# Layer 0's qkv and up products in plain fp32 from directly loaded weights, in an eight-core transformer kernel

## Chip, cores and metric

The kernel runs on 8 cores of one Trainium2 chip; every core works on its own 4 of the 32 batch rows and the cores exchange nothing. The metric is the device time in microseconds (us) of the slowest core; less is better. Engines are named as in the profile: PE (TensorE), DVE (VectorE), ACT (ScalarE), POOL (GpSimd), SP (the queue that issues the transfers).

## The reference

`x` is 32 x 128 x 144 (32 samples, 128 tokens, 144 channels), `cond` is 32 x 144. Four stages follow one another, each on the result of the last:

```
mod = silu(c) @ w_mod + b_mod          # shift, scale, gate for attention and MLP
# layers 0, 2, 3: a block with 16 heads of 9 channels
xn  = ln(x) * (1 + sc_msa) + sh_msa
q, k, v = split(xn @ w_qkv + b_qkv)    # 144 -> 432
q, k = ln(q, g_q), ln(k, g_k)          # layer 0 only, over the 9 channels of a head
x = x + g_msa * (softmax(q k^T / 3) v @ w_proj + b_proj)
xn2 = ln(x) * (1 + sc_mlp) + sh_mlp
x = x + g_mlp * (gelu(xn2 @ w1 + b1) @ w2 + b2)      # 144 -> 576 -> 144
# layer 3: four experts instead, the two best of each token, softmax of their gate logits
# layer 1: a rotation
U, _ = qr(P)                           # P is 144 x 64, the same for all samples
R = expm(A(silu(cond) @ W.T + b))      # 64 x 64 skew, one for each sample
x = x + ((x U) R - x U) U^T
```

## The kernel before

**Order.** A function `order()` gives each step (a *stage* with its indices) a number, its place; a planner simulates the engines with a table of costs and makes of it one static list for each engine, which that engine works through in order. Where the planner sees TensorE without work it puts in a *hum*: a matmul of a constant 128 x 128 bf16 tile into an idle PSUM bank (L1807), which nobody reads. The number of hums is fixed when the kernel is built; PE executes all of them, whether it is late or not.

**Two chains before layer 2.** Layer 0 of the 4 samples (attention sample by sample, MLP in 2 groups of 2 samples) runs interleaved with layer 1's preparation. That is a blocked QR in 8 steps t of 8 columns: `fl` (a copy of the panel to `s_EL`, L1666), eight `fk` on DVE (L1684, L1687, L1693, L1697), small products on PE with copies on DVE (`s_US` L1705 and others), and so on to the next `fl`; behind the last step come `fs` (`s_SN`, `s_PW`) and `pu` (L2057 to L2059), the factor of U. The matrix exponentials go beside it. With `pu` done the rotation can run: `ru` (L1958, L1959, 2 plain fp32 matmuls of 256 columns), `rz`, `rr` (L1968), `rw`, `rv` (L1975), `re`. Then layer 2's attention begins.

**A split product.** fp32 activations and weights of the qkv and up products are each held as a rounded part and a rest, both fp32r. `mm_split` (L1793) makes four fp32r matmuls of them: high by high, low by high, high by low, and one whose rows hold both parts of the last 16 channels and the bias. What it needs:

- weights: `wd` (SP, `in_main` and `in_mains` into the staging tiles SG, SGS), `wc` (DVE, layer 0's q and k columns centred over each head), `wt` (ACT casts, L1083 and L1084), `wl` (DVE rests, L1403 and L1404). Layer 0 has five pieces: 3 x 144 columns (q, k, v), and 577 + 63 for up; layers 2 and 3 have 432 columns and pieces of 577.
- activations: `xt` (PE transposes), `xe` (modulation into FA), `xs` (ACT casts L1099 and L1101, DVE rests L1436 and L1438) for attention, one per pair of samples; `mxt`, `mxe` (into FM), `mxs` (ACT casts, DVE L1542 and L1544) for the MLP, one per group.
- `qkv` is one mm_split of 432 columns per sample, `up` five of 256 columns per group; `ue` is the gelu of a chunk (ACT, L1208), `dn` the way down (L1943, 10 matmuls of 144 columns), `de` and `madd` add it to x.

There is one FA and one FM: `xe` of the next pair waits for the `xs` that read the tile. WF[2], the up weights of layer 2, is the same tile as WF[0], so its casts wait for layer 0's last up. ACT's table of functions is exchanged between softmax (L1158) and gelu (L1208).

## Time and profile before

| | |
|---|---|
| time, median of 3 runs | 339.64 us (339.08 to 339.75) |
| time of the profiled execution | 339.85 us |
| its span, slowest core (core 6) | 338.0 us |
| span of the fastest core (core 4) | 328.7 us |
| busy on core 6: PE, DVE, ACT, POOL | 314.6, 206.3, 155.8, 77.4 us |
| mean granted TensorE clock, core 6 and core 4 | 0.939 and 0.968 |

The span is from a core's first instruction to its last; the execution's own time is 1.85 us more. A busy PE includes the hums. A granted clock of 1.00 is 2.4 GHz, 0.50 is the other level, 1.2 GHz.

### The profile page before, as it was taken

How to read it: one execution, taken by the hardware profiler on the slowest of the kernel's cores; microseconds unless marked ns; L12 is line 12 of the kernel's file. 1: busy time of each engine (PE TensorE's matmuls, PEld its weight loads, DVE VectorE, ACT ScalarE, POOL GpSimd, SP SyncE). 2: the span in 40 equal slices, each digit the busy share in tenths (PEclk: the TensorE clock that was granted, in tenths of full speed). 3: DMA queues.
4: the chain of work that ended last, by engine and by line, in shares of the span. 5: the costliest groups of instructions: out<-in, count | busy, mean ns of one | idle time of the engine just before them, and what ended most of it. 6: DMA issues, size and time to landing. Idle time of an engine off the chain costs nothing.

```text
span 338.0 us, 9056 instructions; the slowest of 8 cores (328.7 to 338.0 us)
## 1 busy us (share of the span) xinstructions
PE 314.6 (93%) x3674; PEld 271.6 (80%) x3674; DVE 206.3 (61%) x761; ACT 155.8 (46%) x360; POOL 77.4 (23%) x103
## 2 busy tenths in 40 slices
PE   2999999998999987999999899999999999899994
PEld 2695977987787976888878787889988878799994
DVE  2556853679859898858557877723565385433621
...
PEclk9999987699769999799999989999996997999999
...
GB/s 104 209 171 188 154 90 38 43 2 2 0 2 65 3 3 3 0 3 2 51 122 185 143 59 2 0 2 3 3 2 2 0 2 2 1 2 2 17 2 17
DMA packets 9993, 14.37 MB, mean 43 GB/s; under 512 B 2418, under 2 KB 6349, under 8 KB 9824
## 3 DMA queue, kind: packets, MB, share of 16 engines
...
q14 instruction: 12, 0.10, 0.1%
...
## 4 chain that ended last, share of the span: by engine, by line
PE 62%; DVE 18%; issue 11%; ACT 5%; POOL 2%; DMA 1%; SPq 1%; POOLq 0%; DVEq 0%; ACTq 0%
PE p_S L1807 18%; PE p_B L1793 7%; PE p_B L1943 5%; DVE s_MX L1480 4%; PE p_B L1799 3%; PE p_B L1898 3%; PE p_B L2068 3%; DVE s_PH L1684 2%; PE p_B L1807 2%; DVE s_TM L1693 2%; DVE s_RC L1687 2%; DVE s_EL L1697 2%; PE p_B L1815 1%; PE p_B L1816 1%; PE p_B L1873 1%
## 5 line engine op out<-in xcount | busy, mean ns | idle before, releaser
L1807 PE MATMUL p_S<-s_eye 128*128 128x128 bf16 x1218 | 87.4, 235 | 7.8 <-DMA s_eye<-in_eye 6.5
L1807 PEld LDWEIGHTS p_S<-s_eye 128*128 128x128 bf16 x1218 | 80.6, 107 | 13.1 <-DMA s_eye<-in_eye 6.5
L1480 DVE TENSOR_REDUCE s_MX<-p_S 128x4 f32<-128x512 f32 x48 | 31.0, 684 | 1.9 <-PE p_S L1861 1.6
L1208 ACT ACTIVATE s_H<-p_B,s_pC 128x256 f32<-128x256 f32 (+1 forms) x49 | 22.4, 478 | 16.1 <-PE p_B L1793 15.7
L1943 PE MATMUL p_B<-s_pC,s_H 128*128 128x144 f32 (+1 forms) x220 | 29.1, 288 | 0.0
L1158 ACT ACTIVATE s_Pm<-p_S 128x1024 f32<-128x1024 f32 x24 | 24.1, 1024 | 9.2 <-PE p_S L1889 9.2
L1943 PEld LDWEIGHTS p_B<-s_pC,s_H 128*128 128x128 f32 (+1 forms) x220 | 27.5, 190 | 0.6 <-issue 0.3
L1036 POOL TENSOR_TENSOR s_IS<-s_RC,s_halfp 64x6 f32<-64x6 f32 (+1 forms) x16 | 16.4, 1023 | 49.5 <-DVE s_RC L1687 49.5
L1005 POOL TENSOR_TENSOR s_X<-s_X,s_GA 128x144 f32<-128x144 f32 x12 | 5.9, 488 | 88.5 <-DVE s_GA L1509 88.5
L1001 POOL TENSOR_TENSOR s_s<-s_s,s_half 128x32 f32<-128x32 f32 x4 | 21.7, 5429 | 9.0 <-DVE s_s L1448 9.0
L1799 PE MATMUL p_B<-s_eye,s_QK 128*128 128x128 f32 x144 | 22.1, 289 | 0.7 <-DVE s_QK L1490 0.5
L1684 DVE TENSOR_SCALAR s_PH<-s_EL,s_TH 128x1 f32<-128x1 f32 (+1 forms) x63 | 17.0, 270 | 3.7 <-POOL s_EL L1029 2.4
L1807 PE MATMUL p_B<-s_eye 128*128 128x128 bf16 x267 | 18.5, 231 | 0.7 <-ACT s_FA L1060 0.5
L1015 POOL TENSOR_TENSOR s_X<-s_X,s_GM 128x288 f32<-128x288 f32 x6 | 4.8, 795 | 62.0 <-DVE s_GM L1613 31.9
L1799 PEld LDWEIGHTS p_B<-s_eye,s_QK 128*128 128x128 f32 x144 | 16.3, 145 | 2.7 <-DVE s_QK L1490 0.9
L1807 PEld LDWEIGHTS p_B<-s_eye 128*128 128x128 bf16 x267 | 16.9, 104 | 1.6 <-DVE s_FA L1428 0.6
L1693 DVE SCALAR_TENSOR_TENSOR s_TM<-s_EL,s_RC 128x80 f32<-128x80 f32 (+13 forms) x63 | 16.4, 261 | 2.2
L1793 PE MATMUL p_B<-s_XMh,s_WFh 128*128 128x256 f32 x49 | 15.5, 317 | 0.0
L1622 DVE SCALAR_TENSOR_TENSOR s_CQ<-p_B,s_rw,s_CQ 128x144 f32<-128x144 f32 x14 | 4.5, 363 | 17.2 <-PE p_B L1943 17.2
L1861 PE MATMUL p_S<-s_KT,s_QT 27*128 27x128 f32 x192 | 13.9, 282 | 0.4 <-DVE s_MX L1480 0.4
L1697 DVE TENSOR_TENSOR s_EL<-s_EL,s_TM 128x80 f32<-128x80 f32 (+13 forms) x63 | 12.6, 200 | 2.2
L1793 PE MATMUL p_B<-s_XMs,s_WFs 80*128 80x256 f32 x49 | 13.9, 283 | 0.0
...
## 6 DMA issues: line engine op xcount, KB each, us to landing
...
```

The source lines that it names most:

```text
L1001: e.tensor_tensor(s32[n % 2][:, 3, :], s32[n % 2][:, 2, :], half[:, :], ALU.pow).then_inc(SEM["n1p"], 1)
L1036: e.tensor_tensor(IS[:, c], RC[0:64, c], halfp[0:64, :].to_broadcast([64, n]), ALU.pow).then_inc(SEM["fi"], 1)
L1158: e.activation(Pm[n % 2][:, 1024 * half:1024 * half + 1024], bank["s2", i][:, :], ACT.Exp, scale=SCALE).then_inc(SEM["ex"], 1)
L1208: e.activation(hb[0:n, to, :], bank["up", i][0:n, 0:128 * G], ACT.Gelu_apprx_tanh, bias=b1[l][0:n, 5 * x + to:5 * x + to + 1]).then_inc(SE ...
L1480: e.tensor_reduce(MX[n % 2][:, 4 * q:4 * q + 4], bank["s1", (n, q // 2)][:, 512 * (q % 2):512 * (q % 2) + 512].rearrange("p (h k) -> p h k ...
L1684: link(e.tensor_scalar(PH[q, c:c + 1], x, TH[q, :], x, ALU.is_ge, ALU.add))
L1693: link(e.scalar_tensor_tensor(tm, E[q, k:k + 1, k + 1:W + 1].to_broadcast(size), RC[q, c:c + 1], E[q, k + 1:W + 3, k:k + 1].to_broadcast(s ...
L1697: e.tensor_tensor(x, x, tm, ALU.subtract).then_inc(SEM["fk"], 1)
L1793: r = e.matmul(o, x if swap else y, y if swap else x, start=(j == 0), stop=(j == 3))
L1799: r = e.transpose(bk[:, 128 * j:128 * j + 128], QK[n % NQK][:, c:c + 128].bitcast(F32), eye[:, :])
L1807: e.matmul(bk[:, 0:128], warm, warm, start=True, stop=True)
L1943: ins = e.matmul(bk[:, 256 * i2:256 * i2 + C], hb[0:n, c, 128 * t:128 * t + 128], w2[l][0:n, 5 * x + c, :], start=(c == 0), stop=(c == 4))
```

## The change

Layer 0's qkv and up become `mm_plain`: two matmuls in plain fp32, one over 128 rows and one over 17 (16 channels and the bias), straight from FA or FM and from weights that a transfer puts into place (WQ[0], `tails`, a part of `packC[3]`, B2). For layer 0 there are no staging pieces, no `wt`, no `wl`, no `xs`, no `mxs`. `wc` works in place on WQ[0] (17 rows where there were 80). FA and FM are two tiles each, used in turn. WF[2] has a tile of its own. The transfer of layer 3's pack waits for layer 0's last up, since its tile holds layer 0's up weights until then.

```diff
-for l_, part_, width_ in ((0, "q", 432), (0, "f", FCOLS[0]), (2, "q", 432), (2, "f", FCOLS[2]), (3, "q", 432),
-                          (3, "f", FCOLS[3])):
-    step_ = 144 if (l_, part_) == (0, "q") else SGC
+for l_, part_, width_ in ((2, "q", 432), (2, "f", FCOLS[2]), (3, "q", 432), (3, "f", FCOLS[3])):
...
-        put(p + 0.3, "xs", u)
+        if l:
+            put(p + 0.3, "xs", u)
...
-        WF[0], WQ[0] = split_tiles("WF", 0, FCOLS[0]), split_tiles("WQ", 0, 432)
-        WF[2], WQ[2] = WF[0], split_tiles("WQ", 2, 432)
+        WQ[0] = sb("WQ0", [128, 432]), tails[32:49, 0:432]
+        WF[0] = packC[3][:, 1280:1280 + FF], B2[0:17, :, :].rearrange("p x c -> p (x c)")
+        WF[2], WQ[2] = split_tiles("WF", 2, FCOLS[2]), split_tiles("WQ", 2, 432)
...
-        FA = (sb("FA1", [128, 256]), sb("FA2", [80, 256]))
-        FM = (sb("FM1", [128, 128 * G]), sb("FM2", [80, 128 * G]))
+        FAS = [(sb(f"FA1{i}", [128, 256]), sb(f"FA2{i}", [80, 256])) for i in range(2)]
+        FMS = [(sb(f"FM1{i}", [128, 128 * G]), sb(f"FM2{i}", [80, 128 * G])) for i in range(2)]
...
                         if l == 3:
                             w.wait_ge(*at("ru", NG - 1))
+                            w.wait_ge("up", UPS[NG - 1, 0, 4])
...
-                    if l == 2 and part == "f":
-                        w.wait_ge("up", UPS[NG - 1, 0, 4])
                     e.copy(W_[0][:, r], SG[:, k, 0:c]).then_inc(SEM["wh"], 1)
...
+            def mm_plain(o, X_, W_, m, n, swap):
+
+                low = 32 if swap else 0
+                for j in range(2):
+                    x, y = X_[j][low:low + 17, m] if j else X_[j][:, m], W_[j][:, n]
+                    r = e.matmul(o, x if swap else y, y if swap else x, start=(j == 0), stop=(j == 1))
+                return r
...
-                    w.wait_ge(*at("xsl", u))
+                    if l == 0:
+                        w.wait_ge(*at("xe1a", n))
+                        w.wait_ge(*at("xe2", n))
+                        w.wait_ge(*at("wc", 1))
+                        mm_plain(bk[:, 0:432], FAS[u % 2], WQ[0], slice(128 * k, 128 * k + 128), slice(0, 432), True).then_inc(SEM["qkv"], 1)
+                        continue
...
+                    if l == 0:
+                        w.wait_ge("mxe1a", G * m + G)
+                        w.wait_ge("mxe2", G * m + G)
+                        w.wait_ge("d_wf0", 32)
+                        n = 64 if c == 4 else 128
+                        mm_plain(bk[0:n, 0:128 * G], FMS[m % 2], WF[0], slice(0, 128 * G), slice(lo, lo + n), False).then_inc(SEM["up"], 1)
+                        continue
```

The planner makes new lists. Over the whole kernel PE has 1485 hums before and 1291 now; up to layer 2's first qkv 1051 and 845. ACT's list has two exchanges of its table more in layer 0 (gelu, softmax, gelu, where there was one change to gelu). Three places of the lists follow.

PE before, from layer 0's first qkv on (rows of L1793 with WQ are mm_split, L2016 and L2036 a QR step):

```order
65 L1793 MATMUL p_B<-s_WQh,s_XAh 128x432
66 L1793 MATMUL p_B<-s_WQh,s_XAl 128x432
67 L1793 MATMUL p_B<-s_WQl,s_XAh 128x432
68 L1793 MATMUL p_B<-s_WQs,s_XAs 128x432
69 L1793 MATMUL p_B<-s_WQh,s_XAh 128x432
```

PE now at the same place; L1830 is mm_plain, L1871 and L1872 are the transposes of the second pair:

```order
36 L1830 MATMUL p_B<-s_WQ,s_FA 128x432
37 L1830 MATMUL p_B<-s_tails,s_FA 128x432
38 L2036 MATMUL p_B<-s_GATE 64x8 x3
39 L2039 MATMUL p_B<-s_QL,s_GATE 64x8
40 L2042 MATMUL p_B<-s_GATE 64x8x8 x3
41 L2044 MATMUL p_B<-s_GATE 64x8x8
42 L1830 MATMUL p_B<-s_WQ,s_FA 128x432
43 L1830 MATMUL p_B<-s_tails,s_FA 128x432
```

Two matmuls stand where four stood, and the first qkv is row 36 of the list, where it was row 65: it now stands ahead of a QR step's products, not behind them.

PE before, the last chunk of layer 0's second up, and what follows it up to the first hums behind `rr`:

```order
314 L1793 MATMUL p_B<-s_XMh,s_WFh 128x256
315 L1793 MATMUL p_B<-s_XMl,s_WFh 128x256
316 L1793 MATMUL p_B<-s_XMh,s_WFl 128x256
317 L1793 MATMUL p_B<-s_XMs,s_WFs 128x256
318 L1958 MATMUL p_B<-s_pC,s_U 128x256
319 L1959 MATMUL p_B<-s_pC,s_U 128x256
320 L1943 MATMUL p_B<-s_pC,s_H 128x144 x10
321 L1968 MATMUL p_B<-s_ZW,s_HS 64x128 x2
322 L1807 MATMUL p_S<-s_eye 128x128 x19
```

PE now, from the last chunk of that up (L1830, 64 rows) on; L1993 is `dn`, L1844 a hum, L2107 to L2109 `pu`, L2008 and L2009 `ru`:

```order
275 L1830 MATMUL p_B<-s_FM,s_B 64x256
276 L1844 MATMUL p_S<-s_eye 128x128 x17
277 L1993 MATMUL p_B<-s_pC,s_H 128x144 x10
278 L1844 MATMUL p_S<-s_eye 128x128 x52
...
285 L1844 MATMUL p_S<-s_eye 128x128 x51
286 L2107 MATMUL p_B<-s_QOT,s_PW 128x144
287 L2108 MATMUL p_B<-s_PW,s_QOT 128x128
288 L2109 MATMUL p_B<-s_PW,s_QOT 16x128
289 L1844 MATMUL p_S<-s_eye 128x128 x23
290 L2008 MATMUL p_B<-s_pC,s_U 128x256
291 L2009 MATMUL p_B<-s_pC,s_U 128x256
```

The second up and down stood behind `pu`, around the first `ru`; they now stand ahead of `pu`, and 23 hums lie between `pu` and `ru`.

DVE before, around `fs` (L1724, L1726), the end of the QR; L1403 and L1404 are the rests of layer 2's weights:

```order
466 L1697 TENSOR_TENSOR s_EL<-s_EL,s_TM 64x4x2
467 L1681 TENSOR_SCALAR s_PH<-s_EL,s_TH 64x1
468 L1724 TENSOR_SCALAR s_SN<-p_B 64x64
469 L1726 TENSOR_TENSOR s_PW<-s_PW,s_SN 64x128
470 L1542 TENSOR_TENSOR s_XMl<-s_FM,s_XMh 128x256
471 L1544 TENSOR_TENSOR s_XMs<-s_FM,s_XMs 16x256
472 L1403 TENSOR_TENSOR s_WFl<-s_SG,s_WFh 128x577
473 L1404 TENSOR_TENSOR s_WFs<-s_SGS,s_WFs 17x577
474 L1403 TENSOR_TENSOR s_WFl<-s_SG,s_WFh 128x63
475 L1404 TENSOR_TENSOR s_WFs<-s_SGS,s_WFs 17x63
```

DVE now, near the end of the QR (L1713 to L1726 are `fk` of the last step, L1753 and L1755 `fs`; L1427 and L1428 the rests of layer 3's weights):

```order
460 L1710 TENSOR_SCALAR s_PH<-s_EL,s_TH 64x1
461 L1664 COPY s_pC<-p_B 128x128
462 L1427 TENSOR_TENSOR s_WFl<-s_SG,s_WFh 128x577
463 L1428 TENSOR_TENSOR s_WFs<-s_SGS,s_WFs 17x577
464 L1753 TENSOR_SCALAR s_SN<-p_B 64x64
465 L1755 TENSOR_TENSOR s_PW<-s_PW,s_SN 64x128
466 L1427 TENSOR_TENSOR s_WFl<-s_SG,s_WFh 128x577
467 L1428 TENSOR_TENSOR s_WFs<-s_SGS,s_WFs 17x577
468 L1427 TENSOR_TENSOR s_WFl<-s_SG,s_WFh 128x577
469 L1428 TENSOR_TENSOR s_WFs<-s_SGS,s_WFs 17x577
```

Layer 3's rests (four pairs of 577 columns and one of 432) stood behind layer 2's first qkv; all of them now stand in the last QR step or right behind it, one pair just ahead of `s_SN`.

## Rows read from the trace of the kernel before

**Rows 1.** Cores: span and mean granted clock, of the fastest and the slowest.

```profile
core 4: 328.7 us, clock 0.968
core 6: 338.0 us, clock 0.939
```

**Rows 2.** The page: busy time, clock by slice, and the last chain's shares.

```profile
PE 314.6 (93%) x3674; PEld 271.6 (80%) x3674; DVE 206.3 (61%) x761; ACT 155.8 (46%) x360; POOL 77.4 (23%) x103
...
PEclk9999987699769999799999989999996997999999
...
PE 62%; DVE 18%; issue 11%; ACT 5%; POOL 2%; DMA 1%; SPq 1%; POOLq 0%; DVEq 0%; ACTq 0%
```

**Rows 3.** Windows, core 6: length, then busy PE, PEld, DVE, ACT, POOL; clock; DMA.

```profile
30.00:60.00 30.00, 30.00 (x282) 23.95 (x281) 18.71 (x78) 12.23 (x45) 15.19 (x9) 0.85 0.37 101
60.00:100.00 40.00, 38.36 (x476) 32.57 (x474) 30.05 (x122) 15.87 (x47) 10.93 (x10) 0.82 0.04 10
100.00:150.00 50.00, 45.39 (x649) 38.68 (x650) 42.15 (x173) 22.53 (x50) 18.08 (x21) 0.97 0.06 13
150.00:184.90 34.90, 34.79 (x430) 30.05 (x429) 21.70 (x76) 13.83 (x41) 5.99 (x9) 1.00 0.27 84
184.90:240.60 55.70, 53.12 (x684) 46.01 (x681) 34.98 (x93) 32.66 (x61) 9.99 (x17) 0.97 0.13 34
```

**Rows 4.** Longer windows: from PE's start, from the first panel copy, from `pu`.

```profile
6.48:184.90 178.42, 172.06 (x2092) 143.08 (x2093) 124.78 (x516) 72.57 (x205) 54.76 (x57) 0.92 0.23 64
...
165.74:184.90 19.16, 19.16 (x210) 16.02 (x209) 10.29 (x29) 10.09 (x28) 2.96 (x4) 1.00 0.49 152
...
11.60:164.50 152.90, 146.54 (x1808) 120.97 (x1807) 113.34 (x484) 59.14 (x172) 51.80 (x53) 0.91 0.18 50
```

**Rows 5.** PE in time: two plain fp32 products of 432 columns (start, length).

```profile
14.04 0.89 PE L1815 MATMUL p_B<-s_Pm,s_sT 128*4 128x432 f32 x2
...
15.68 0.89 PE L1815 MATMUL p_B<-s_Pm,s_sT 128*4 128x432 f32 x2
```

**Rows 6.** PE in time: layer 0's second qkv, and what stands behind it.

```profile
45.60 0.36 PE L1793 MATMUL p_B<-s_WQh,s_XAh 128*128 128x432 f32 x1
...
46.48 0.28 PE L2016 MATMUL p_B<-s_eye,s_US 128*8 128x128 f32 x1
```

**Rows 7.** PE in time: pu, the second up, ru, dn.

```profile
165.74 0.51 PE L2057 MATMUL p_B<-s_QOT,s_PW 64*128 64x144 f32 x2
...
166.72 0.38 PE L1793 MATMUL p_B<-s_XMh,s_WFh 128*128 128x256 f32 x1
...
169.20 0.60 PE L1958 MATMUL p_B<-s_pC,s_U 128*128 128x256 f32 x2
169.72 0.69 PE L1959 MATMUL p_B<-s_pC,s_U 16*128 16x256 f32 x2
170.35 2.72 PE L1943 MATMUL p_B<-s_pC,s_H 128*128 128x144 f32 x20
```

**Rows 8.** PE in time: hums at 0.50, hums at 1.00, layer 2's first qkv.

```profile
40.97 3.27 PE L1807 MATMUL p_S<-s_eye 128*128 128x128 bf16 x30
...
181.46 3.63 PE L1807 MATMUL p_S<-s_eye 128*128 128x128 bf16 x62
184.90 0.44 PE L1793 MATMUL p_B<-s_WQh,s_XAh 128*128 128x432 f32 x1
```

**Rows 9.** DVE groups up to 184.9 us: busy, mean ns | idle before.

```profile
L1403 DVE TENSOR_TENSOR s_WFl<-s_SG,s_WFh 128x577 fp32r<-128x577 f32 x3 | 2.3, 762 | 7.9 <-ACT s_WFs L1084 7.9
L1404 DVE TENSOR_TENSOR s_WFs<-s_SGS,s_WFs 17x577 fp32r<-17x577 f32 x3 | 2.3, 750 | 0.1
...
L1436 DVE TENSOR_TENSOR s_XAl<-s_FA,s_XAh 128x256 fp32r<-128x256 f32 x3 | 1.2, 413 | 0.0
...
L1403 DVE TENSOR_TENSOR s_WQl<-s_SG,s_WQh 128x144 fp32r<-128x144 f32 x3 | 0.9, 297 | 0.0
```

**Rows 10.** ACT groups: the exchanges to gelu.

```profile
L1208 ACT ACT_TABLE_LOAD x5 | 6.4, 1283 | 0.1
```

More of the change, by code:

```diff
@@ L49 @@
 PIECES = []
-for l_, part_, width_ in ((0, "q", 432), (0, "f", FCOLS[0]), (2, "q", 432), (2, "f", FCOLS[2]), (3, "q", 432),
-                          (3, "f", FCOLS[3])):
-    step_ = 144 if (l_, part_) == (0, "q") else SGC
-    PIECES += [(l_, part_, c, min(step_, width_ - c)) for c in range(0, width_, step_)]
+for l_, part_, width_ in ((2, "q", 432), (2, "f", FCOLS[2]), (3, "q", 432), (3, "f", FCOLS[3])):
+    PIECES += [(l_, part_, c, min(SGC, width_ - c)) for c in range(0, width_, SGC)]
 def last_piece(l, part):
@@ L550, in order @@
     for j, (l, part, c0, c) in enumerate(PIECES):
-        s = {(0, "q"): -29.0, (0, "f"): -2.0}.get((l, part), {0: W2, 2: W2, 3: W3}[l]) + 0.01 * j
+        s = {2: W2, 3: W3}[l] + 0.01 * j
         put(s - 0.5, "wd", j)
@@ L554, in order @@
             put(s - 0.5, "pk", l, part)
-        for k, stage in enumerate(("wc", "wt", "wl")):
-            if stage != "wc" or j < 2:
-                put(s + 0.001 * k, stage, j)
+        for k, stage in enumerate(("wt", "wl")):
+            put(s + 0.001 * k, stage, j)
+    put(-29.5, "pk", 0, "q")
+    put(-2.5, "pk", 0, "f")
+    for j in range(2):
+        put(-29.0 + 0.01 * j, "wc", j)
     base = {0: -20.0, 2: 100.0, 3: BASE3}
@@ L589, in order @@
         for k, stage in enumerate(("mln", "mxh", "mxs", "rt")):
-            if stage != "rt" or l == 3:
+            if stage in ("mln", "mxh") or stage == "mxs" and l or l == 3:
                 put(p + 0.01 * k, stage, m)
@@ L879, in high_twice, with fa_free, fm_free @@
             return both(n, KAT + HD, 0)[:, :, :, 0:2 * HD].rearrange("p w h (s d) -> p w h s d", d=HD)
+        U0 = B // 2
+        def fa_free(w, u):
+            if u >= 2 * U0:
+                w.wait_ge(*at("xsl", u - 2 - U0))
+            elif u >= 2:
+                w.wait_ge(*at("qkv", 2 * u - 3))
+        def fm_free(w, m):
+            if m >= NG + 2:
+                w.wait_ge(*at("mxsl", m - 2 - NG))
+            elif m >= 2:
+                w.wait_ge("up", UPS[m - 2, 0, 4])
         def x_ready(l, b):
@@ L1078, in scalar_program @@
                     w.wait_ge(f"d_sg{k}", 32 * (j // NSG + 1))
-                    if l == 0 and part == "q" and c0 < 2 * C:
-                        w.wait_ge("wc", c0 // C + 1)
-                    if l == 2 and part == "f":
-                        w.wait_ge("up", UPS[NG - 1, 0, 4])
                     e.copy(W_[0][:, r], SG[:, k, 0:c]).then_inc(SEM["wh"], 1)
@@ L1536, in vector_program @@
                     m = i[0]
-                    w.wait_ge(*at("mxsh", m))
-                    if m:
+                    FM = FMS[m % 2]
+                    w.wait_ge(*at("mxsh", m - NG))
+                    if m > NG:
                         w.wait_ge("up", UPS[m, 0, 0] - 1)
@@ L1794, in mm_split @@
                 return r
+            def mm_plain(o, X_, W_, m, n, swap):
+                low = 32 if swap else 0
+                for j in range(2):
+                    x, y = X_[j][low:low + 17, m] if j else X_[j][:, m], W_[j][:, n]
+                    r = e.matmul(o, x if swap else y, y if swap else x, start=(j == 0), stop=(j == 1))
+                return r
             def turn(n, part, bk):
```

65 lines of the change are left out of this document (39 added, 26 removed).

## Prediction

> **What bounds the kernel now.** I read the cores first, then the page, the windows, and PE in time. The slowest core's span is 338.0 us at a mean clock of 0.939, the fastest's 328.7 at 0.968 [rows 1]. All cores have the same lists, so 9.3 us between them come with the clock. Core 6 was at 1.2 GHz for 2 x 0.061 x 338.0 = 41 us, core 4 for 2 x 0.032 x 328.7 = 21 us: 9.3 us for 20 us more at half rate, 0.46 us for each. The page then says PE: 93% busy, 62% of the last chain, DVE 18% of it [rows 2]. But much of that busy time is hums, which are work only in that the list makes PE do them: they stand where the planner expected PE to wait. So PE's list sets the least time, and where its work really waits, it waits for the DVE chain of the QR. The windows show how little slack is left over: from PE's start at 6.48 to layer 2's first qkv at 184.90 PE is busy 172.06 of 178.42 us, idle 6.4 [rows 4]. From the panel copy at 11.6 to `s_SN` at 164.5 DVE is busy 113.34 of 152.90 us [rows 4], idle 39.6; it is near full only from 100 to 150, 42.15 of 50 [rows 3]. The clock is at 0.85 and 0.82 from 30 to 60 and from 60 to 100, at 0.97 from 100 to 150 and at 1.00 up to 184.90 [rows 3]: 9.0 + 14.4 + 3.0 = 26 of the 41 us at half rate lie ahead of layer 2, most of them among layer 0's attention and the early QR steps. A change to layer 0 has to show itself as an earlier first qkv of layer 2; behind it only PE's hum counts and the places of layer 3's weights differ.
>
> The sum is made against the profiled execution, 339.85 us (span 338.0 and 1.85 around it), which is 0.2 above the median of 339.64.
>
> **The change on PE, where each matmul costs.**
> - *qkv.* Plain fp32, 432 columns over 128 and over 17 rows, takes 15.68 - 14.04 = 1.64 us [rows 5]. A split one takes 46.48 - 45.60 = 0.88 [rows 6]. Four samples: 4 x 0.76 = **+3.0 us**. Half the instructions, but twice the time. Bounds: the products of rows 5 are not followed by others that would hide their start, so 2.6 to 3.4.
> - *up.* Five split chunks took 169.20 - 166.72 = 2.48 us, 0.50 each; two plain products of 256 columns, over 128 and over 16 rows, took 170.35 - 169.20 = 1.15 [rows 7]. By width from rows 5 it would be 1.64 x 256 / 432 = 0.97. `ru` stands alone and pays its start, five chunks in a row do not; I take the middle, 1.06: 10 x 0.56 = **+5.6 us**, from 4.7 to 6.5. The last chunk has 64 weight columns, but still 256 moving ones, so it costs as much.
> - *hums.* 62 took 184.90 - 181.46 = 3.44 us, 0.0555 each; at 0.50, 30 took 3.27 us, 0.109 each [rows 8]. The list has 194 fewer: **-10.8 us**, up to 2 us more if many of those fell in half-rate stretches.
>
> PE's list therefore shrinks by 10.8 - 3.0 - 5.6 = **2.2 us** (1 to 5). The Trainium skill has a rule that speaks against this change (FP8 and Floating Point Precision, TensorE Precision Notes): true fp32 takes four passes through the array. A plain pair is then eight passes where a split product has four, the double; an up chunk would be twice 0.50, 1.00, and the term +5.0 for my +5.6. The measured qkv, 1.64 for 0.88, is a little under that double.
>
> **On DVE.** Gone in layer 0: one pair of 577 columns (0.762 + 0.750), three of 144 (0.297 each, six instructions), four rests of activations of 256 columns with their small parts (eight of about 0.413) [rows 9], and the 63-column pair, which I put at 0.4: 1.5 + 1.8 + 3.3 + 0.4 = 7.0 us. Moved ahead of layer 2: four pairs of 577 and one of 432 columns, 4 x 1.51 + about 1.2 = 7.2 us. So ahead of layer 2 DVE has the same work; 7 us less stand in layer 2, where DVE is busy 34.98 of 55.70 us [rows 3] and it is worth little. What changes is where: the layer-0 rests stood early, among QR steps with DVE waits, and the layer-3 ones stand late. Two 577 pairs stand behind `s_PW` and before the rotation's additions, 3.0 us; DVE is busy only 10.29 of the 19.16 us from `pu` on [rows 4], which hides them as long as their transfers are in time. One pair stands ahead of `s_SN` and thus ahead of `pu`: up to +1.5 us if DVE isn't waiting there anyway.
>
> **On ACT.** The casts for these pieces go, and two exchanges of the table come, 1.283 us each [rows 10], 2.6 us. ACT is 46% busy [rows 2], 22.53 of 50 us where layer 0's softmax and gelu stand [rows 3], so I cost them at nothing; without that cover it would be +2.6, since the second group's gelu feeds `dn`, which now stands ahead of `pu`. The Trainium skill puts a switch at 1283 ns of load and some 1380 ns of drain (ScalarE: Activation LUTs, What ACT_TABLE_LOAD costs); by that page the bound would be +5.3 for +2.6. The load's length is that of the row; the drain is in no row here.
>
> **What moves behind pu.** Before, the second up (2.48 us) and `dn` (173.0 - 170.35 = 2.65) stood around `ru` [rows 7]. They now stand ahead of `pu`, and of hums there are 150 in the new list between `pu` and layer 2's qkv, where there were 130. The 19.16 us [rows 4] become 19.16 - 2.48 - 2.65 + 20 x 0.0555 = 15.1 us. That is 4 us earlier only if `pu` keeps its time; the list ahead of it grows by what has moved.
>
> **Waits.** Of the 6.4 us in which PE is idle, and of the 26 us at half rate, some should go: layer 0's attention starts earlier (no casts or rests between `xe` and qkv, qkv ahead of a QR step's products and not behind them), FA has two tiles, and DVE's wait for casts (7.9 us in all at L1403 [rows 9]) loses the share that belongs to layer 0's pieces. That could be nothing, or all 6.4. I take **-1.7 us**, a quarter, because the hums taken out were cover for such waits and their going will open others.
>
> Sum: 339.85 - 2.2 - 1.7 = 335.95, less 0.2 for the median: **335.7 us**.
>
> **Rivals.**
> - *The QR chain runs free.* DVE, not PE, set `pu`: 39.6 us of its idle time lie in the QR. Without PE products late behind layer 0's casts, each step t begins earlier. If a quarter of that idle time goes, `pu` could stand 10 us earlier; PE's list doesn't let all of it through. What it lets through is its own 2.2 and the whole 6.4 us of idle time, 339.85 - 0.2 - 8.6 = 331.0, and 0.46 for each us that less waiting takes off the half rate: 330 with 2, 327 with 8; 332.5 if a quarter of the idle stays. I say 330. For it: long waits of DVE before 100 us. Against it: PE's list is fixed, and its idle time is just 6.4 us.
> - *Slower, through the clock.* Hums are what keeps PE going while DVE works. 206 of 1051 ahead of layer 2 are gone, 11.4 us, and the plain products can't replace them at other places. If the stretches from 30 to 100 us, already at 0.85 and 0.82 [rows 3], or those around the QR's later steps, now 0.97 and 1.00, drop, each us more at half rate costs 0.46. It decides above (3.9 + 0.7) / 0.46 = 10 us more than the 41 of now; at 15 us more the time is 335.7 + 6.9 = 342.6. For it: cores with the same list differ by 20 such us. Against it: from 30 to 60 us PE is busy 30.00 of 30.00 us and still at 0.85 [rows 3], so cover by any work at all doesn't hold the clock, and its loss need not drop it. The Trainium skill (TensorE: Matmul & The Clock Gate, What's actually happening) has the half rate as the default, which activity releases; by that rule alone PE, busy throughout, would have been at 1.00 there, and the rows disagree.
> - *No change.* The hums were where PE waits for DVE; DVE's work ahead of layer 2 is the same to 0.2 us, and so the time without hums turns into idle time: 339 to 340.3.
>
> **How the numbers follow.** Forecast 0.46, its own range 333 to 338.9; free QR chain 0.22; no change 0.10; slower 0.22, 340.4 to 344. About 0.2%, 0.7 us, is what a measurement of this kernel can tell from no change. Faster: 0.46 + 0.22 and a little of the third case = 0.69; same 0.09; slower 0.22. The range for 8 in 10 goes from 329.5, which leaves out the lower part of the free chain, to 342, which leaves out the slower half of the clock case.
>
> **What would show it.** Right: a plain qkv of 1.6 us, an up chunk of 1.0 to 1.1, layer 2's first qkv near 181 us, 15 us behind `pu`, PE's hums fewer by 194 and PE's idle time ahead of layer 2 under 6 us, clocks as before. The free chain shows as a `pu` before 158 and a qkv near 175. The clock rival shows as more than 51 us at half rate on the slowest core. No change shows as PE idle for some 10 us more. What would make me wrong most likely is the clock, of which the lists tell nothing, or a layer-3 transfer that comes late for the rests now standing ahead of `pu`, and so holds DVE up in the last QR step.

## The result, and the profile after

The changed kernel takes 368.85 us (median of 4; 364.81 to 370.07), the one before took 339.36 (338.70 to 339.75): ratio 1.0888, 95% interval 1.0837 to 1.0939. It is 29 us slower where 4 us less were forecast, and far outside the range. The profiled execution is the shortest of them, 364.81 us, span 363.0. Medians and the table of clocks below count every execution, while ratios leave out those of a slower state, in which one die runs longer at a lower clock (half of e5's and e10's; of e12 and e15 there are no others, and their ratios include them): without it no mean h of the table moves by more than 10 us, and e5 takes 340.4 us and e10 345.5.

The cores, all eight:

```profile
core 0: 354.0 us, clock 0.874
core 1: 363.0 us, clock 0.844
core 2: 348.5 us, clock 0.886
core 3: 351.0 us, clock 0.887
core 4: 354.4 us, clock 0.874
core 5: 351.8 us, clock 0.887
core 6: 339.3 us, clock 0.919
core 7: 339.0 us, clock 0.918
```

Against [rows 1] the clock is what stands out: core 1 is at 1.2 GHz for 2 x 0.156 x 363.0 = 113 us, the best core for 56, where the slowest before had 41 and the best 21. The page of core 1, busy time, clock and last chain, to be laid beside [rows 2]:

```profile
PE 344.8 (95%) x3480; PEld 278.1 (77%) x3480; DVE 200.0 (55%) x743; ACT 153.5 (42%) x344; POOL 77.5 (21%) x103
...
PEclk9997558555655999999599985599999898999999
...
PE 73%; issue 12%; DVE 6%; ACT 3%; POOL 2%; DMA 1%; SPq 1%; POOLq 0%; ACTq 0%; DVEq 0%
...
L1844 PE MATMUL p_S<-s_eye 128*128 128x128 bf16 x1138 | 79.9, 232 | 6.5 <-DMA s_eye<-in_eye 6.1
...
L1844 PE MATMUL p_B<-s_eye 128*128 128x128 bf16 x153 | 14.9, 270 | 0.0
```

DVE's share of the chain fell from 18% to 6%; PE has 73% of it, where it had 62%. The hums are 1138 + 153 = 1291, as the lists say. Windows on core 1 (length, busy PE, PEld, DVE, ACT, POOL, clock, DMA) show where:

```profile
31.00:54.00 23.00, 23.00 (x97) 10.98 (x97) 10.83 (x49) 7.03 (x18) 13.13 (x6) 0.50 0.42 127
54.00:61.00 7.00, 6.85 (x85) 6.09 (x82) 3.71 (x9) 3.91 (x15) 2.14 (x2) 0.93 0.38 100
61.00:113.00 52.00, 50.84 (x387) 38.69 (x387) 30.21 (x115) 16.74 (x48) 14.53 (x11) 0.54 0.10 29
113.00:206.19 93.19, 91.89 (x1071) 71.34 (x1070) 66.27 (x266) 38.07 (x93) 20.37 (x32) 0.93 0.13 43
...
6.10:206.20 200.10, 197.48 (x1891) 145.36 (x1891) 124.49 (x511) 74.19 (x197) 56.81 (x60) 0.79 0.23 66
...
206.20:363.00 156.80, 147.32 (x1594) 132.77 (x1591) 73.07 (x218) 77.99 (x147) 17.97 (x30) 0.91 0.01 3
```

PE is busy 23.00 of 23.00 us from 31 to 54 and 50.84 of 52.00 from 61 to 113, both at the low level. Against [rows 3], the loss is above all in layer 0's attention and the early QR. Layer 2's first qkv stands at 206.2 us, 21 late, and of the 25 us that the span is longer less than 4 come behind it. On this core there is half-rate time behind it too, 2 x 0.09 x 156.8 = 28 us of its 113; on the seven others the clock behind layer 2's first qkv was 0.96 to 0.99, and in the kernel before 0.95 to 0.97 on all eight. In time, core 1's PE from the first plain qkv to the fall:

```profile
29.10 0.99 PE L1830 MATMUL p_B<-s_WQ,s_FA 128*128 128x432 f32 x2
30.02 0.99 PE L1830 MATMUL p_B<-s_tails,s_FA 17*128 17x432 f32 x2
30.94 0.41 PE L2036 MATMUL p_B<-s_GATE 64*64 64x8 f32 x3
...
32.33 1.81 PE L1830 MATMUL p_B<-s_WQ,s_FA 128*128 128x432 f32 x2
34.07 1.80 PE L1830 MATMUL p_B<-s_tails,s_FA 17*128 17x432 f32 x2
35.80 0.47 PE L1871 MATMUL p_B<-s_eye,s_XHA 128*128 128x128 f32 x1
```

The first pair takes 30.94 - 29.10 = 1.84 us at full rate, not the 1.64 forecast; the second, at half rate, 35.80 - 32.33 = 3.47. Behind it, `pu` and layer 2:

```profile
190.54 0.51 PE L2107 MATMUL p_B<-s_QOT,s_PW 64*128 64x144 f32 x2
...
206.19 0.44 PE L1822 MATMUL p_B<-s_WQh,s_XAh 128*128 128x432 f32 x1
```

15.65 us between them, against 19.16 in [rows 4] and 15.1 forecast. That part came as worked out. And chunks of the first up, at full rate:

```profile
134.94 0.70 PE L1830 MATMUL p_B<-s_FM,s_pC 128*128 128x256 f32 x2
135.56 0.69 PE L1830 MATMUL p_B<-s_FM,s_B 17*128 17x256 f32 x2
136.19 0.70 PE L1830 MATMUL p_B<-s_FM,s_pC 128*128 128x256 f32 x2
```

1.25 us a chunk, where 1.06 was taken.

**One law for all cores.** Every execution gives span and mean clock of eight cores, and so h = 2 x (1 - clock) x span, the time at half rate. Within one kernel the spans lie on a line in h (correlation 0.92 or more in each). The table has that line, with the mean h over cores and executions, and the mean h of the core that was slowest. The line's first number, its start, is an estimate of the span with no half-rate time at all; that is where the cost of added or removed work shows, apart from the clock. It is an extrapolation: no core of the changed kernel had less than 55 us of h, and a line through only the lower or only the upper half of its points starts at 316 or at 321.

| kernel (executions) | line of the spans | mean h | h of the slowest | median time, us |
|---|---|---|---|---|
| before (71, beside all runs) | 319.0 + 0.46 h | 32 | 40 | 339.4 |
| changed (6) | 318.5 + 0.39 h | 97 | 126 | 368.9 |
| e1 old list, plain products (4) | 330.2 + 0.46 h | 37 | 59 | 358.7 |
| e2 old list, 200 hums fewer (6) | 313.9 + 0.36 h | 54 | 76 | 344.1 |
| e5 old list, fp32 hums (10) | 322.7 + 0.41 h | 35 | 51 | 344.9 |
| e7 old list, 56 hums more (10) | 321.0 + 0.50 h | 28 | 35 | 341.4 |
| e3 new list, 204 hums more (4) | 326.7 + 0.38 h | 46 | 76 | 352.0 |
| e10 new list, 172 hums, none at the products (4) | 324.6 + 0.45 h | 39 | 56 | 352.1 |
| e12 new list, 188 hums, thin (5) | 325.2 + 0.44 h | 44 | 65 | 357.5 |
| e8 new list, 332 hums more (4) | 333.4 + 0.43 h | 33 | 71 | 364.6 |
| e4 new list, bf16 products (4) | 313.1 + 0.37 h | 70 | 87 | 347.9 |
| e9 new list, 128 rows (5) | 316.1 + 0.37 h | 54 | 79 | 346.7 |
| e13 new list, 80 rows (6) | 313.9 + 0.43 h | 49 | 62 | 341.9 |
| e14 as e13, 96 hums more (4) | 318.5 + 0.43 h | 51 | 84 | 357.7 |
| e15 as e13, full modulation (5) | 314.0 + 0.43 h | 36 | 64 | 345.9 |
| e16 old list, full modulation (11) | 320.3 + 0.40 h | 27 | 41 | 338.7 |
| e17 old list, padded columns (12) | 320.0 + 0.45 h | 28 | 41 | 339.5 |

Of the two kernels, the lines begin at 319.0 and 318.5: without the clock the change is worth nothing that stands out from the 2 or 3 us by which such a start is uncertain. Nearly all of the 29 us is h: 126 instead of 40 on the slowest core, 318.5 + 0.39 x 126 = 368 against 319.0 + 0.46 x 40 = 337.

### The profile page after: what moved, and what is told of

Same layout as the page of the kernel before. It is cut to its first block, busy times and chain, and to the rows that moved or that the text cites. A ratio compares the mean times of both kernels' runs of the same rounds, so it can differ in the third digit from the quotient of the medians.

```text
span 363.0 us, 8615 instructions; the slowest of 8 cores (339.0 to 363.0 us)
## 1 busy us (share of the span) xinstructions
PE 344.8 (95%) x3480; PEld 278.1 (77%) x3480; DVE 200.0 (55%) x743; ACT 153.5 (42%) x344; POOL 77.5 (21%) x103
## 4 chain that ended last, share of the span: by engine, by line
PE 73%; issue 12%; DVE 6%; ACT 3%; POOL 2%; DMA 1%; SPq 1%; POOLq 0%; ACTq 0%; DVEq 0%
PE p_S L1844 14%; PE p_B L1830 7%; PE p_B L1993 5%; PE p_B L1836 5%; PE p_B L1822 5%; PE p_B L1941 4%; PE p_S L1932 3%; PE p_B L1844 3%; PE p_S L1904 3%; PE p_B L2118 3%; DVE s_MX L1506 2%; PE p_B L1916 2%; PE p_B L1852 2%; PE p_B L1853 2%; PE p_B L1951 1%
## 5 line engine op out<-in xcount | busy, mean ns | idle before, releaser
L1844 PE MATMUL p_S<-s_eye 128*128 128x128 bf16 x1138 | 79.9, 232 | 6.5 <-DMA s_eye<-in_eye 6.1
L1844 PEld LDWEIGHTS p_S<-s_eye 128*128 128x128 bf16 x1138 | 72.7, 105 | 14.9 <-DMA s_eye<-in_eye 6.1
L1993 PE MATMUL p_B<-s_pC,s_H 128*128 128x144 f32 (+1 forms) x220 | 30.1, 294 | 0.1
L1993 PEld LDWEIGHTS p_B<-s_pC,s_H 128*128 128x128 f32 (+1 forms) x220 | 28.6, 196 | 0.4 <-issue 0.3
L1836 PE MATMUL p_B<-s_eye,s_QK 128*128 128x128 f32 x144 | 25.8, 322 | 0.0
L1904 PEld LDWEIGHTS p_S<-s_KT,s_QT 27*128 27x128 f32 x192 | 13.2, 220 | 6.3 <-DVE s_MX L1506 4.1
L1713 DVE TENSOR_SCALAR s_PH<-s_EL,s_TH 128x1 f32<-128x1 f32 (+1 forms) x63 | 17.0, 270 | 1.3
L1904 PE MATMUL p_S<-s_KT,s_QT 27*128 27x128 f32 x192 | 16.3, 321 | 0.8 <-DVE s_MX L1506 0.8
L1932 PE MATMUL p_S<-s_QT,s_KT 29*128 29x128 f32 x192 | 16.3, 327 | 0.6 <-DVE s_MX L1506 0.4
L1188 ACT COPY s_OT<-p_B 128x512 f32<-128x512 f32 x12 | 7.0, 584 | 22.2 <-PE p_B L1941 22.2
L1941 PE MATMUL p_B<-s_Pm,s_VA 128*32 128x128 f32 x384 | 16.3, 324 | 0.0
L1932 PEld LDWEIGHTS p_S<-s_QT,s_KT 29*128 29x128 f32 x192 | 13.2, 226 | 4.1 <-issue 2.6
L1844 PE MATMUL p_B<-s_eye 128*128 128x128 bf16 x153 | 14.9, 270 | 0.0
```

The lines of the kernel that those rows point to most:

```text
L1836: r = e.transpose(bk[:, 128 * j:128 * j + 128], QK[n % NQK][:, c:c + 128].bitcast(F32), eye[:, :])
L1844: e.matmul(bk[:, 0:128], warm, warm, start=True, stop=True)
L1904: ins = e.matmul(bk[:, c:c + 128], QT[n % NT][q, j, :], KT[n % NT][q, j, :], start=True, stop=True)
L1932: ins = e.matmul(bk[:, c:c + 128], KT[n % NT][q, j, :], QT[n % NT][q, j, :], start=True, stop=True)
L1941: ins = e.matmul(bk[32 * r:32 * r + 32, 128 * j:128 * j + 128], VA[n % NVA][:, h, :], Pm[n % 2][:, 512 * r + 128 * j:512 * r + 128 * j + 1 ...
L1993: ins = e.matmul(bk[:, 256 * i2:256 * i2 + C], hb[0:n, c, 128 * t:128 * t + 128], w2[l][0:n, 5 * x + c, :], start=(c == 0), stop=(c == 4))
```

## The experiments

**First four: products or list?** Two things changed together: the products, and the lists with their hums. Each was taken alone. e1 puts plain products into the old list:

```diff
+                if W_ is LAYER0[0] and not isinstance(e, Probe):
+                    for j, (t_, rows) in enumerate(((0, 128), (2, 17))):
+                        x, y = X_[t_][0:rows, m].bitcast(F32), W_[t_][0:rows, n].bitcast(F32)
+                        r = e.matmul(o, x if swap else y, y if swap else x, start=(j == 0), stop=(j == 1))
+                    return r
```

> The kernel before with its lists on all engines, its casts, rests and hums; only PE's instructions of layer 0's qkv and up are two plain fp32 matmuls (rows 0 to 127 and 17 rows of the small tile) where there were four fp32r ones. They read the rounded high parts, so the low parts are left out of layer 0's result. Theory L (the new lists, with fewer hums at other places, let the clock fall): the clock stays where it was, about 43 us at half rate on the slowest core, and the time is 339.4 + 3.0 + 5.6 = 348 at most. Theory P (the plain products themselves let it fall, wherever they stand): over 60 us at half rate, first from the qkv at 45 us on, and more than 355 us. Theory W (the new waits and places on DVE and ACT cost the time, the clock follows): 348 at most, as L.

358.71 us, ratio 1.0530 (1.0453 to 1.0607). The start of the line is 11.2 us up. By the two pieces that the trace after gives, 4 x (1.84 - 0.88) + 10 x (1.25 - 0.50) = 11.3: the products' own time explains all of that, and the 8.6 forecast was too small. The mean h is 37 for 32, the slowest core's 59 for 40. So in the old list the plain products cost some clock, but nothing like 97 us. These are the windows of its slowest core, core 1:

```profile
31.00:54.00 23.00, 23.00 (x230) 15.66 (x230) 16.09 (x67) 11.27 (x38) 9.14 (x8) 1.00 0.47 133
54.00:61.00 7.00, 7.00 (x50) 3.83 (x50) 3.35 (x14) 2.05 (x8) 6.23 (x3) 0.88 0.03 6
61.00:113.00 52.00, 49.84 (x644) 42.08 (x644) 38.83 (x160) 22.42 (x63) 18.30 (x14) 0.85 0.09 24
113.00:180.00 67.00, 63.31 (x730) 50.15 (x724) 44.81 (x183) 21.15 (x52) 13.70 (x23) 0.87 0.02 6
```

And the same stretches before, on core 6:

```profile
54.00:61.00 7.00, 7.00 (x49) 6.92 (x49) 2.73 (x11) 2.51 (x12) 5.64 (x3) 0.52 0.19 49
61.00:113.00 52.00, 49.82 (x653) 41.78 (x652) 40.72 (x168) 21.93 (x60) 18.70 (x15) 0.87 0.08 18
113.00:180.00 67.00, 62.82 (x812) 53.88 (x810) 49.09 (x194) 26.23 (x66) 16.29 (x25) 0.97 0.08 24
```

From 61 to 113 us the clock is nearly what it was. Most of what e1 loses on this core stands from 113 us on, where the up products are (145 to 186 us): 0.87 for 0.97, 13 us more at half rate.

L and W, at most 348 us, fail. P's numbers (60 us, over 355) are about met, though not the place it named, from the qkv at 45 us on. 11.2 of the 19.6 us are the products' own time; 19 us more h on the slowest core at 0.46 are the other 8.7. e2 takes 200 hums out of the old list:

```diff
+                    hums += 1
+                    if 321 < hums <= 521 and not isinstance(e, Probe):
+                        continue
```

> The kernel before, with 200 hums fewer on PE (the 322nd to the 521st, all that stood from 56 to about 101 us), and nothing else changed. Theory L: that is what held the clock; the stretch from 54 us on stays at half rate, 70 us or more in all, and the time is 345 or more. Theory P: hums don't matter as long as the products are split; the clock as before, and the time between 328 (200 x 0.0555 us saved) and 339.4 (all of it given back as waits). Theory W: as P.

344.13 us, ratio 1.0128 (1.0039 to 1.0216). Core 6:

```profile
54.00:61.00 7.00, 4.92 (x24) 4.86 (x24) 3.97 (x16) 4.06 (x17) 5.23 (x1) 0.50 0.36 95
61.00:113.00 52.00, 49.22 (x440) 38.75 (x438) 37.87 (x156) 19.72 (x54) 18.70 (x15) 0.54 0.04 11
```

From 54 us on the clock stays low for as long as hums are missing, 0.54 where it was 0.87, though PE is busy 49.22 of 52.00 us, hardly less than before. Removing 11 us of work that nobody needs makes the kernel 4 us slower by the ratio, with 76 us at half rate on the slowest core. That is theory L's mechanism, a little under its 345 us. e3 gives the new list 204 hums, with this call ahead of the products (20 before a qkv, 8 before an up chunk, 11 before a modulation product):

```diff
+            def more(bk, n):
+                for _ in range(0 if isinstance(e, Probe) else n):
+                    e.matmul(bk[:, 0:128], warm, warm, start=True, stop=True)
```

> The changed kernel with 204 hums more on PE, 20 ahead of each of layer 0's four qkv products, 8 ahead of each of its ten up chunks, 11 ahead of each of the four products that make the modulation of layers 2 and 3; all lists else as they are. They take 204 x 0.0555 = 11.3 us at full rate. Theory L: with as many hums as before, the clock comes back, half-rate time on the slowest core falls from 114 us to under 60, and the time from 368.9 to 350 or less. Theory P: the clock falls as it did, and the time is 368.9 + 11 = 380. Theory W: 368.9 to 380.

352.02 us: 17 us less for 204 more matmuls, though the four executions are wide apart, three from 347.5 to 353.7 and one at 382.6. Mean h 97 to 46; from 31 to 54 us all eight cores of the profiled execution are at 1.00. The start of the line rises by 8.2 us, a little less than the 11.3 that they take. e4 makes layer 0's products bf16, four instead of two:

```diff
+                    for j in range(4):
+                        q = j == 3
+                        x, y = X_[q][low:low + 17, m] if q else X_[q][:, m], W_[q][:, n]
+                        x, y = x.bitcast(BF)[:, 1::2], y.bitcast(BF)[:, 1::2]
```

> The changed kernel with its lists; layer 0's qkv and up products are four bf16 matmuls (on the upper halves of the fp32 values, so their precision is left out) in place of two plain fp32 ones, about as long as the split ones: 0.8 us for 432 columns and 0.5 for 256. Theory L: the lists still let the clock fall; the time falls by the products' 8.6 us and what they cost at half rate, to some 355. Theory P: the clock is that of before, about 43 us at half rate, and the time 340 or less. Theory W: 360, with the clock where it is now.

347.93 us, ratio 1.0277 (1.0158 to 1.0396). Mean h is 70, between the two: the products have a share in it, the list the rest. So neither L nor P alone, and neither forecast of the time (355, or 340 and less) is met.

**Is it the kind of work?** e5 replaces every fourth bf16 hum by a plain fp32 matmul and drops the others:

```diff
+                        if hums % 4:
+                            continue
+                        bk = take(stage, i)
+                        e.matmul(bk[:, 0:128], eye[:, :], eye[:, :], start=True, stop=True)
+                        continue
```

> The kernel before, all lists as they are, but of PE's 1485 hums (bf16, 0.0555 us each) every fourth is a plain fp32 matmul of the same 128 x 128 tile (about 0.22 us, from 1.64 us for 864 columns by width) and the other three are gone: PE is as busy as before, with another kind of work. Theory K (the kind of work counts: long runs of plain fp32 let the clock fall however busy PE is, and bf16 hums bring it back): far more than 41 us at half rate, over 100, and 365 us or more. Theory B (what counts is only that PE is busy): the clock as before and 339 to 343 us.

344.92 us, median of 10, ratio 1.0036 (0.9982 to 1.0090). Five executions took 340.0 to 340.5 us, five 349.4 to 353.1, and in each of the latter one core had 65 us of h, more than any core had in the 71 executions before; why is open. Mean h 35 for 32. Theory K, that plain fp32 as such lets the clock fall to over 100 us of h, fails: 371 fp32 matmuls of a full tile hold it nearly as 1485 bf16 ones do. Theory B, that only being busy counts, fits e5 but fails by the windows of the changed kernel, PE busy 23.00 of 23.00 us at 0.50.

**More hums, elsewhere.** e7 puts 14 hums ahead of each modulation product of layers 2 and 3 in the old list:

> The kernel before with 56 hums more, 14 ahead of each of the four products that make the modulation of layers 2 and 3 (two of them stand at 50 to 54 us, ahead of the stretch at half rate that all cores show). Cost at full rate 56 x 0.0555 = 3.1 us. Theory K: the fall at 54 us goes, 10 us less at half rate give 4 to 5 us back, and the time is 337 to 339. Theory B: the clock as before, and 342.

341.36 us, ratio 1.0056 (1.0004 to 1.0108). The fall at 54 us is gone, 1.00 from 54 to 61 us on seven cores and 0.92 on the eighth, but mean h falls only from 32 to 28. e8 is e3 with 8 hums more ahead of each half of layer 0's score products:

> The changed kernel with the 204 hums more of the third run and 128 more still, 8 ahead of each half of layer 0's score products (16 places), since that run still had the stretch from 60 to 105 us at half rate. Cost at full rate 128 x 0.0555 = 7.1 us. Theory K: half-rate time falls from 52 us to 25 or less, 12 us back for 7, and the time is 345 to 349. Theory B: 352 + 7 = 359.

364.61 us, ratio 1.0759 (1.0562 to 1.0956). e10 is e8 without the hums at qkv and up:

> The changed kernel with 172 hums more, none of them at layer 0's qkv and up: 8 ahead of each half of layer 0's score products (128) and 11 ahead of each of the four modulation products of layers 2 and 3 (44). At full rate they cost 9.5 us. Theory H: the stretch at half rate from 61 to 113 us shrinks, the mean over cores falls from 97 us to 60 or less, and the time to 355 to 360. Theory Q (what lets the clock fall are the plain qkv products at 29 us, and the rest follows from that one fall): the mean stays over 80 and the time is 370 or more.

352.14 us, ratio 1.0166 (1.0088 to 1.0244); two executions near 345.5 and two near 358.6. e12 has hums at all these places, 10 ahead of a qkv, 4 ahead of an up chunk and of half a score product, 11 ahead of a modulation product:

> The changed kernel with 188 hums more, thinly everywhere: 10 ahead of each of layer 0's qkv, 4 ahead of each up chunk, 4 ahead of each half of its score products, 11 ahead of each of the four modulation products of layers 2 and 3. At full rate 10.4 us. Theory H: like the third run, which had 204 in fewer places (352 us, mean half-rate time 46): 345 to 352. Theory Q: the hums ahead of the qkv decide; with half as many there, 355 or more.

357.50 us, ratio 1.0506 (1.0441 to 1.0571). In e3, e8, e10 and e12, the new list with hums put back, mean h is 33 to 46. Theory Q, that all follows from one fall at the qkv, fails, though e12's time is in its range: in e12 all eight cores are at 0.99 or 1.00 from 31 to 54 us, and in e10 two cores do fall there (0.51 and 0.52) and are back at 0.97 from 61 to 113. e10 is no run without any hum near the qkv, since two of its four groups of 11 stand ahead of modulation products at 27 and 35 us; what it shows is that on six of eight cores (0.93 to 1.00 from 31 to 54 us) the plain products over 17 rows keep the clock once more hums stand around them. But time doesn't follow the mean. In e8's profiled execution one core had 4 us of h and a span of 334.3, another 72 and 363.2, and the kernel waits for the latter. e7 saves 3 to 4 us of mean h and its line starts 2 us higher, so nothing is gained. The forecasts of e7 (337 to 339), e8 (345 to 349) and e12 (345 to 352) by "fewer h, less time" all missed by leaving out that spread.

**Rows of the array.** In the changed kernel half of the plain products' time is spent on 17 of 128 rows, and so is half of the modulation products'. e9 lets the second matmul use the first one's 128 rows:

```diff
+                    if not isinstance(e, Probe):
+                        x, y = X_[0][:, m], W_[0][:, n]
```

> The changed kernel; the second of the two plain fp32 matmuls of layer 0's qkv and up works on the 128 rows of the first instead of its own 17 rows (so the last 16 channels and the bias are left out, the others counted twice). Its time at full rate is the same, 0.92 us for 432 columns. Theory R (rows count: a matmul over 17 rows does little to hold the clock, one over 128 does): the stretch from 31 to 53 us at half rate becomes shorter, mean half-rate time over cores falls from 97 us by 15 or more, and the time from 369 to 361 or less. Theory H (what is missing is full-tile work between layer 0's small products, behind 57 us; rows of the plain products make no difference): 97 us and 369 as before.

346.68 us, 22 us less, mean h 54 for 97, with the same number of matmuls, the same columns and the same lists. A pair was expected to take as long as before; four matmuls of 128 rows in a row took 37.88 - 34.88 = 3.00 us, 1.50 a pair for 1.84. Its core 1 in the window in which the changed kernel had 0.50, and behind:

```profile
31.00:54.00 23.00, 20.65 (x192) 15.06 (x189) 18.16 (x69) 11.01 (x34) 18.98 (x7) 0.93 0.58 145
54.00:61.00 7.00, 7.00 (x18) 1.28 (x16) 6.34 (x27) 1.38 (x4) 1.31 (x1) 0.50 0.01 4
61.00:113.00 52.00, 52.00 (x490) 43.48 (x489) 29.64 (x121) 19.74 (x51) 11.35 (x11) 0.61 0.08 23
```

PE is less busy in the first window than in the changed kernel, 20.65 for 23.00, and yet the clock is 0.93; over all eight cores it is 0.91 to 0.98 where it was 0.50 to 0.63. The windows hold different pieces of the list, as the slower kernel is behind. The same piece of the list, from the first plain product to the small products of the next QR step, ends so in the changed kernel, where it begins at 29.10 (core 1):

```profile
54.47 0.55 PE L2076 MATMUL p_B<-s_GATE 8*64 8x48 f32 x3
```

and begins and ends so in e9:

```profile
28.68 1.72 PE L1832 MATMUL p_B<-s_WQ,s_FA 128*128 128x432 f32 x4
...
43.30 0.37 PE L2078 MATMUL p_B<-s_GATE 8*64 8x48 f32 x3
```

25.4 us against 14.6. Theory R stands, for the first stretch; the second, from 54 us on, is as low as it was, 0.61 for 0.54. e13 makes it a version with the full result: 80 activation rows (they exist), against a weight tile that is zero outside the 17:

```diff
+        ZQ = H[0][0:80, 0:2, :].rearrange("p a b -> p (a b)")[:, 0:432]
+        WQ[0] = WQ0, ZQ[32:49, :]
...
+                    if j and not isinstance(e, Probe):
+                        x, y = X_[1][0:80, m], (ZQ if swap else ZF)[:, n]
```

> The changed kernel; the second plain matmul of layer 0's qkv and up works on 80 rows instead of 17: the activations have 80 rows anyway, and the weights stand in a tile that is zero in the other 63 rows, so the result is the full one. Same time at full rate. Theory R (rows in use hold the clock, zeros or not): as in the run with 128 rows, mean half-rate time over cores near 54 us instead of 97, time 346 to 350. Theory D (it is live data that counts, and rows of zeros do nothing): 97 us and 369.

341.91 us, ratio to the kernel before 1.0076 (1.0046 to 1.0105): 27 us better than the changed kernel, 2.6 us worse than before, and under the 346 to 350 forecast. Mean h 49 for 97. Zeros do as well as live data: from 31 to 54 us the eight cores have 0.91 to 0.99. The windows of core 1, and its products in time:

```profile
31.00:54.00 23.00, 20.67 (x194) 14.31 (x194) 17.22 (x67) 11.86 (x37) 18.21 (x10) 0.99 0.52 133
54.00:61.00 7.00, 7.00 (x36) 3.67 (x35) 6.11 (x22) 1.97 (x5) 2.29 (x1) 0.50 0.12 25
61.00:113.00 52.00, 52.00 (x442) 41.30 (x441) 29.88 (x121) 18.10 (x48) 11.33 (x11) 0.58 0.08 23
```

```profile
37.87 0.99 PE L1838 MATMUL p_B<-s_WQ,s_FA 128*128 128x432 f32 x2
38.70 0.89 PE L1838 MATMUL p_B<-s_H,s_FA 80*128 80x432 f32 x2
39.43 0.89 PE L1838 MATMUL p_B<-s_WQ,s_FA 128*128 128x432 f32 x2
40.15 0.89 PE L1838 MATMUL p_B<-s_H,s_FA 80*128 80x432 f32 x2
```

A pair takes 39.43 - 37.87 = 1.56 us, where with 17 rows it took 1.84. The padded matmul is not only harmless to the clock but quicker, 0.73 for 0.92, and so is its neighbour over 128 rows, 0.72 to 0.83. An up chunk takes 0.97 where it took 1.25:

```profile
126.54 0.70 PE L1838 MATMUL p_B<-s_FM,s_pC 128*128 128x256 f32 x2
...
127.51 0.60 PE L1838 MATMUL p_B<-s_FM,s_pC 128*128 128x256 f32 x2
```

Most of the line's drop from 318.5 to 313.9 is that: 4 x 0.28 + 10 x 0.28 = 3.9 us. It also leaves a question open. e9 and e13 changed two things at once, the rows in use and the 0.28 us that a pair over 128 and 17 rows takes longer; no run tells apart which of the two the clock follows.

e14 adds 96 hums to e13:

> The kernel with padded rows and 96 hums more, 4 ahead of each half of layer 0's score products and 8 ahead of each of the four modulation products of layers 2 and 3, for the stretches at half rate that the run with 128 rows still had (50 to 83 and 89 to 105 us). At full rate they cost 5.3 us. Theory R: the mean over cores falls by 20 us or more, to 35, and the time to 339 to 344. Theory D: 355 or more.

357.73 us: a miss. Mean h 51 for 49, the slowest core's 84 for 62. 5.3 us of hums were paid and no clock was bought; in other places, as in e3 and e10, hums had bought it. Why not here stays open.

**The second stretch.** It holds the modulation products of layers 2 and 3 (4 stationary columns; 128 and 17 rows). e15 and e16 give them a full tile, in e13 and in the kernel before:

```diff
+                    if l and not isinstance(e, Probe):
+                        e.matmul(bk[:, 0:432], eye[:, :], wm[0][:, c], start=True, stop=False)
+                        e.matmul(bk[:, 0:432], eye[:, :], wm[0][:, c], start=False, stop=True).then_inc(SEM["mod_mm"], 1)
+                        continue
```

> The kernel with padded rows, and in addition the four modulation products of layers 2 and 3 (two plain fp32 matmuls each, one with 4 stationary columns and 128 rows, one with 4 columns and 17 rows) work on a full 128 x 128 stationary tile, the unit matrix, with the same 432 moving columns: same time at full rate, but the modulations of layers 2 and 3 are rows of the weights and not the products. Theory R (how much of the array an instruction uses counts, rows and columns): the stretches at half rate between 50 and 108 us shrink, the mean over cores falls from 48 us to 35 or less, and the time from 342 to 337. Theory R1 (rows count, columns don't, since the first of the two had 128 rows all along): the mean falls a little, by 5 us. Theory S (that stretch is due to the small products of the QR): no change, 342.

> The kernel before with the same edit of the four modulation products of layers 2 and 3 (result altered in the same way), nothing else. Two of them stand at 50 to 54 us, right ahead of the stretch from 54 to 65 us in which all eight cores are at half rate. Theory R: that stretch goes on most cores, the mean over cores falls from 35 us to 25, and the time from 339.5 to 335. Theory S: as before, 339.5.

345.89 us (ratio 1.0185, 1.0117 to 1.0254) and 338.72 (0.9976, 0.9925 to 1.0027). In both the mean h goes the way of theory R, 49 to 36 and 32 to 27; in e16 the fall at 54 us, which all eight cores of the kernel before had (0.50 to 0.61 from 54 to 61 us), is gone on all eight, here on core 6:

```profile
31.00:54.00 23.00, 23.00 (x235) 19.89 (x235) 15.62 (x66) 11.29 (x38) 6.92 (x8) 0.85 0.54 143
54.00:61.00 7.00, 7.00 (x68) 5.42 (x67) 3.74 (x15) 2.29 (x10) 7.00 (x3) 1.00 0.10 28
61.00:113.00 52.00, 49.83 (x684) 41.79 (x682) 41.85 (x175) 22.57 (x63) 20.37 (x16) 0.90 0.08 21
```

but on this core the fall at 41 to 44 us [rows 8] is now one at 43 to 49, and the slowest core's h stays at about 40 in e16 and goes from 62 to 64 in e15. The times did not fall as forecast (337 and 335). e17 fills only the unused columns, with zeros, and leaves the 17 rows:

> The kernel before, and only the four modulation products of layers 2 and 3 changed, with the full result: their stationary operands, 4 columns wide, stand in 128-column tiles that are zero in the other 124 columns; the second of each pair keeps its 17 rows. Two memsets, one small one and two small copies on DVE come with it at the start. If columns hold the clock as rows do, zeros or not, the fall at 54 us goes on most cores, the mean half-rate time is near the 27 us of the run with the full unit matrix, and the time 338 to 339 us. If only rows count, or only live data, nothing changes: a mean of 31 to 35 us and 339.5 us.

339.53 us, ratio 1.0001 (0.9962 to 1.0040). The fall at 54 us is there again on all eight cores, 0.55 to 0.78 from 54 to 61 us, on core 6:

```profile
54.00:61.00 7.00, 7.00 (x47) 6.38 (x48) 2.73 (x11) 2.23 (x12) 6.09 (x3) 0.60 0.17 49
```

So it is not the columns that e16 filled that took it away. The mean h of 28 lies between 32 and 27, so a small effect of columns is not excluded. It was the last version tried, and none beats the kernel before by more than its interval.

## Why the prediction was wrong

- *The lists.* 194 hums fewer, the second up and dn ahead of `pu`, 15 us from `pu` to layer 2 (15.65): right. The layer-3 rests at `s_SN` and the table exchanges, put at up to +1.5 us and at nothing, were not measured one by one; the lines, starting at 318.5 and 319.0, leave no room for more than the 2 or 3 us by which they are uncertain.
- *The size of a plain product* was the first step that failed. The terms +3.0 and +5.6 were +3.8 and +7.5, since a qkv takes 1.84 us and not 1.64, an up chunk 1.25 and not 1.06. The price came from products with 4 stationary columns (rows 5) and from a lone `ru`, and the middle between that and a price by width was on the wrong side. e1 shows the sum on its own: 11.2 for 8.6. With it PE's list doesn't shrink by 2.2 us but grows by 0.5, and the line moved by -0.5. With the -1.7 for waits the sum would have been 338.5, and without it 340.2, "no change". The Trainium skill's four passes for true fp32 (FP8 and Floating Point Precision, TensorE Precision Notes), by which a plain pair is twice a split product, gives 1.76 for the 1.84 of the trace after and 1.00 for its 1.25. The trace agrees to within 5% for the qkv and not for the up chunk; with 80 rows e13 has 1.56 and 0.97, both under that rule's figures.
- *"Clocks as before"* was the step that failed and cost the 29 us: the sum has no term for a fall of the clock, and its -1.7 for waits counted on some of the 26 us at half rate to go. It was put as a rival with a chance of 0.22 and a price of 0.46 us per us at half rate; the price was about right (0.39 and 0.46 within the two kernels, 30 us for 86 between them), but its size was taken as 10 to 15 us more and was 86. I had read the hums as cover for waits only. e2 and e3 show that in this kernel they hold the clock, and e9 and e13 that pairs of plain products with a second matmul over 17 rows lose it where hums are few; either remedy, hums (e3: all cores at 1.00 from 31 to 54 us) or rows (e13: 0.91 to 0.99), brings the first stretch back. With the change both came together, 206 hums fewer ahead of layer 2, and up to 4 x 1.84 + 10 x 1.25 = 20 us of plain products, half of it on 17 rows.
- *The argument against that rival* was that PE is busy 30.00 of 30.00 us at 0.85 before [rows 3], so cover doesn't hold the clock. The row was right and the conclusion was not: it says that busy isn't enough, and the right question was what PE was busy with. In the changed kernel PE was busy 23.00 of 23.00 us and granted 0.50, in e9 busy 20.65 and granted 0.93. The Trainium skill (TensorE: Matmul & The Clock Gate, What's actually happening) says that activity releases the clock; if activity is read as busy time, these rows disagree with it.
- *The free QR chain* didn't show: `pu` stands at 190.54 us, where it would have been before 158. PE's idle time between its start and layer 2 is 200.10 - 197.48 = 2.6 us, less than 6.4 as forecast, but with PE at half rate for 84 of these us that is no sign of fewer waits at the same speed. The -1.7 for waits is not shown by any run.

What the experiments leave open: why the time between 54 and 108 us stays mostly at half rate with padded rows (e13), whether the small products of the QR with 64 rows and 8 columns are its cause (no run took them out), whether it is the 17 rows or the longer time of such a pair that costs the clock, and why hums in e14 bought nothing.
